# A third, shared PSUM bank in rotation for the transposes, and one output buffer instead of two

## The diff under test

A function `next_ptb` hands out the banks for all groups of four transposes in turn: pT, pT2 and, as the third, pA read as bf16. Its waits and its reader notes go to pA itself, so that they are shared with the projections that use pA. A block has 16 such groups, so the rotation starts each block one bank further on. The second chunk's output no longer goes into kT_sb but, as the first chunk's does, into o_bf; the waits that went with kT_sb (`hk_done`) and the one on the earlier chunk's `v3_` are gone.

```diff
@@ -138,6 +138,7 @@
         pF = ps("pF", [128, 512])
         pT = ps("pT", [128, 1024], BF16)
         pT2 = ps("pT2", [128, 1024], BF16)
+        pA_bf = pA.bitcast(BF16)
 
         sem_names = ("XIN", "XIN2", "WIN", "WIN2", "WC", "OUT0", "OUT1", "T", "V", "S", "G")
         sems = {n: es.enter_context(nc.semaphore(n)) for n in sem_names}
@@ -274,13 +275,16 @@
             wgate[nm] = cast_val[last]
             return wgate[nm]
 
-        def ptb(lane):
-            return (pT, pT2)[lane]
+        trb = [0]
+
+        def next_ptb():
+            lane = trb[0] % 3
+            trb[0] += 1
+            return (pT, pT2, pA_bf)[lane], (pT, pT2, pA)[lane]
         pC_free = [0]
         scT_free = [0]
         krelu_free = [0]
-        obf_free = [0, 0]
-        v3_prev = [0]
+        obf_free = [0]
         xnbf_free = [0]
         kactT_free = [0]
         xnT_ready = [(0, 0)]
@@ -347,10 +351,10 @@
             xn_done = p0_state["xn_done"]
             for j in (0, 1):
                 for r in range(2):
-                    bank = ptb(r)
+                    bank, bpar = next_ptb()
                     for ii in range(4):
                         i = r * 4 + ii
-                        w = ([xn_done, CONSTS] + bank_gates(bank)) if ii == 0 else ()
+                        w = ([xn_done, CONSTS] + bank_gates(bpar)) if ii == 0 else ()
                         tr(bank[:, ii * 128:(ii + 1) * 128],
                            xn_bf[:, j * 1024 + i * 128: j * 1024 + i * 128 + 128],
                            identb[:], waits=w, inc="T" if ii == 3 else None)
@@ -361,13 +365,13 @@
                             out=d, in_=b[:, 0:512].rearrange("p (a b) -> p a b", a=4)),
                            waits=[("T", tdone), ("T", kactT_free[0]),
                                   ("S", p0_state["scr_done"])], inc="V")
-                        reader(bank, "V")
+                        reader(bpar, "V")
                     else:
                         em("scalar", lambda e, d=dst, b=bank: e.copy(
                             out=d, in_=b[:, 0:512].rearrange("p (a b) -> p a b", a=4)),
                            waits=[("T", tdone), ("T", kactT_free[0]),
                                   ("S", p0_state["scr_done"])], inc="S")
-                        reader(bank, "S")
+                        reader(bpar, "S")
             xnbf_free[0] = val("T")
             xnT_ready[0] = (val("V"), val("S"))
 
@@ -647,9 +651,9 @@
                waits=[("V", val("V"))], inc="V")
             nms_done = val("V")
 
-            bank = ptb(0)
-            for h in range(4):
-                w = bank_gates(bank) if h == 0 else ()
+            bank, bpar = next_ptb()
+            for h in range(4):
+                w = bank_gates(bpar) if h == 0 else ()
                 tr(bank[0:64, h * 128:(h + 1) * 128],
                    Sp_sb[:, j * 256 + h * 64: j * 256 + h * 64 + 64], identb[:],
                    waits=w, inc="T" if h == 3 else None)
@@ -665,10 +669,10 @@
             sme_done = val("S")
 
             for half in range(2):
-                bank = ptb(1 - half)
+                bank, bpar = next_ptb()
                 for ii in range(4):
                     i = half * 4 + ii
-                    w = bank_gates(bank) if ii == 0 else ()
+                    w = bank_gates(bpar) if ii == 0 else ()
                     tr(bank[:, ii * 128:(ii + 1) * 128],
                        k_sb[:, i * 256 + j * 128: i * 256 + j * 128 + 128], identb[:],
                        waits=w, inc="T" if ii == 3 else None)
@@ -687,16 +691,16 @@
                waits=[("V", val("V"))], inc="V")
             pt_done = val("V")
 
-            bank = ptb(1)
-            for h in range(4):
-                w = (bank_gates(bank) + [("V", pt_done)]) if h == 0 else ()
+            bank, bpar = next_ptb()
+            for h in range(4):
+                w = (bank_gates(bpar) + [("V", pt_done)]) if h == 0 else ()
                 tr(bank[0:64, h * 128:(h + 1) * 128], Pt_sb[:, h * 64:(h + 1) * 64], identb[:],
                    waits=w, inc="T" if h == 3 else None)
             tdone = val("T")
             em("vector", lambda e, b=bank: e.tensor_copy(out=PtT_sb[0:64, 0:512],
                                                          in_=b[0:64, 0:512]),
                waits=[("T", tdone)], inc="V")
-            reader(bank, "V")
+            reader(bpar, "V")
             ptT_done = val("V")
 
             for h in range(4):
@@ -773,7 +777,6 @@
                        start=True, stop=True, waits=w,
                        inc="T" if (h == 3 and ii == 1) else None)
             hk_done = val("T")
-            st["hk_done"] = hk_done
             if first:
                 em("vector", lambda e: e.tensor_copy(out=hk_sb[:], in_=pF[:, 0:512]),
                    waits=[("T", hk_done), ("V", val("V"))])
@@ -799,14 +802,10 @@
             spp_done, letc_done = st["spp_done"], st["letc_done"]
             rs4, v2_, v3_, sc4 = st["rs4"], st["v2_"], st["v3_"], st["sc4"]
 
-            ob = (o_bf, kT_sb)[par]
-            w0 = [("T", oD_done), ("T", obf_free[par])]
-            if par == 1:
-                w0.append(("T", st["hk_done"]))
-            em("scalar", lambda e, ob=ob: e.copy(out=ob[:, 0:512], in_=pD[:, 0:512]),
-               waits=w0, inc="S")
+            em("scalar", lambda e: e.copy(out=o_bf[:, 0:512], in_=pD[:, 0:512]),
+               waits=[("T", oD_done), ("T", obf_free[0])], inc="S")
             reader(pD, "S")
-            em("scalar", lambda e, ob=ob: e.copy(out=ob[:, 512:1024], in_=pE[:, 0:512]),
+            em("scalar", lambda e: e.copy(out=o_bf[:, 512:1024], in_=pE[:, 0:512]),
                waits=[("T", o_done)], inc="S")
             reader(pE, "S")
             ocp_done = val("S")
@@ -844,11 +843,11 @@
 
             sq_hist = {}
             for h in range(4):
-                w = [("S", ocp_done), ("V", v3_prev[0])] if h == 0 else (
+                w = [("S", ocp_done)] if h == 0 else (
                     [("S", sq_hist[h - 2])] if h >= 2 else ())
-                em("scalar", lambda e, h=h, ob=ob: e.activation(
+                em("scalar", lambda e, h=h: e.activation(
                     out=sqs[:, (h % 2) * 256:(h % 2) * 256 + 256],
-                    in_=ob[:, h * 256:(h + 1) * 256], func=AF.Square,
+                    in_=o_bf[:, h * 256:(h + 1) * 256], func=AF.Square,
                     accum_out=ssq[:, h:h + 1]),
                    waits=w, inc="S" if h == 3 else None)
                 sq_hist[h] = val("S")
@@ -856,7 +855,6 @@
             em("vector", lambda e: e.tensor_tensor(out=v3_, in0=ssq[:], in1=v2_, op=ALU.mult),
                waits=[("S", sq_done), ("V", val("V"))], inc="V")
             v3_done = val("V")
-            v3_prev[0] = v3_done
             em("scalar", lambda e: e.activation(out=rstd4[:], in_=v3_, func=AF.Ln,
                                                 scale=1.0 / 256.0, bias=c_eps[:, 0:1]),
                waits=[("V", v3_done)])
@@ -869,9 +867,9 @@
             obf_pair = []
             for h in range(4):
                 w = [("V", val("V"))] if h == 0 else ()
-                em("vector", lambda e, h=h, ob=ob: e.tensor_scalar_mul(
-                    out=ob[:, h * 256:(h + 1) * 256],
-                    in0=ob[:, h * 256:(h + 1) * 256], scalar1=sc4[:, h:h + 1]),
+                em("vector", lambda e, h=h: e.tensor_scalar_mul(
+                    out=o_bf[:, h * 256:(h + 1) * 256],
+                    in0=o_bf[:, h * 256:(h + 1) * 256], scalar1=sc4[:, h:h + 1]),
                    waits=w, inc="V" if h % 2 == 1 else None)
                 if h % 2 == 1:
                     obf_pair.append(val("V"))
@@ -882,22 +880,21 @@
             c, first, par = st["c"], st["first"], st["par"]
             obf_pair = st["obf_pair"]
 
-            ob = (o_bf, kT_sb)[par]
             for r in range(2):
-                bank = ptb(r)
+                bank, bpar = next_ptb()
                 for ii in range(4):
                     i = r * 4 + ii
-                    w = (bank_gates(bank) + [("V", obf_pair[r])]) if ii == 0 else ()
-                    tr(bank[:, ii * 128:(ii + 1) * 128], ob[:, i * 128:(i + 1) * 128],
+                    w = (bank_gates(bpar) + [("V", obf_pair[r])]) if ii == 0 else ()
+                    tr(bank[:, ii * 128:(ii + 1) * 128], o_bf[:, i * 128:(i + 1) * 128],
                        identb[:], waits=w, inc="T" if ii == 3 else None)
                 tdone = val("T")
                 em("scalar", lambda e, r=r, b=bank, j=j: e.copy(
                     out=oT_sb[:, j * 1024 + r * 512: j * 1024 + (r + 1) * 512],
                     in_=b[:, 0:512]),
                    waits=[("T", tdone)], inc="S")
-                reader(bank, "S")
+                reader(bpar, "S")
             oT_done = val("S")
-            obf_free[par] = val("T")
+            obf_free[0] = val("T")
 
             for h2 in range(2):
                 bank = (pC, pF)[h2]
```

## The computation

```python
xn = layernorm(x)                       # x: [8, 4096, 1024] float32, one batch per core
# gated slot attention on xn: H = 4 heads, K = V = 256, M = 64 slots
q, k = silu(xn @ Wq), silu(xn @ Wk);  v = xn @ Wv
f = log_sigmoid(xn @ Wf) / 8;  s = 1 - exp(f)
# step over t:
hk = hk * exp(f) + outer(k, s);  p = softmax((q / 16) @ hk)
hv = hv * exp(f) + outer(s, v);  o = p @ hv
attn = (o * rsqrt(mean(o * o) + eps) * g_norm_w) @ Wo
# channel mix on xn
xr, xk = mu * xn + (1 - mu) * xn_prev   # mu_r, mu_k
ffn = sigmoid(xr @ W_r.T) * (square(relu(xk @ W_k.T)) @ W_v.T)
out = x + attn + ffn
```

## Where the time went without the edit

| | before |
|---|---|
| time, median of 2 runs | 1887.04 us (1886.3 to 1887.78) |
| the profiled execution's own time | 1886.41 us |
| its span on the slowest core (core 2) | 1884.8 us |
| spans of the cores | 1879.2 to 1884.8 us |
| mean granted TensorE clock, by core | 0.765 to 0.770 |
| TensorE (PE) matmuls busy | 1287.2 us, 68% |
| VectorE (DVE) busy | 788.8 us, 42% |
| ScalarE (ACT) busy | 510.4 us, 27% |
| GpSimd (POOL) busy | 81.8 us, 4% |
| chain that ended last, by engine | PE 53%, DVE 21%, ACT 10%, issue 7%, DMA 5% |

### Profiler output for the unedited kernel

The page is one execution under the profiler, slowest core; times in us unless marked ns, Lnnn a source line. Parts: engine busy times, 40 slices in busy tenths (PEclk is TensorE's granted clock), DMA queues, the critical chain, the costliest instruction groups (busy, mean ns, idle before and its releaser), DMA issues.

```text
span 1884.8 us, 22958 instructions; the slowest of 8 cores (1879.2 to 1884.8 us)
## 1 busy us (share of the span) xinstructions
PE 1287.2 (68%) x8172; PEld 778.9 (41%) x8172; DVE 788.8 (42%) x1825; ACT 510.4 (27%) x1105; POOL 81.8 (4%) x112
## 2 busy tenths in 40 slices
PE   2406595866859586685958677595867759586774
PEld 1303263534426354442625344362534436253442
DVE  2335435354343535434343543434354343435433
ACT  1102232322223232322323232232323223232322
POOL 1000000000000000000000000000000000000000
PEclk9757596877859687785968778696867859587786
DMA  5870000000000000000000000000000000000000
GB/s 172 258 245 23 11 13 34 12 23 23 23 12 12 34 12 23 23 23 12 12 34 12 23 23 23 12 12 34 12 23 23 23 12 12 34 13 23 23 1 23
DMA packets 19135, 65.76 MB, mean 35 GB/s; under 512 B 2256, under 2 KB 3664, under 8 KB 19024
## 3 DMA queue, kind: packets, MB, share of 16 engines
q0 software_dynamic: 12736, 47.19, 7.0%
q1 hardware_dynamic: 6288, 17.12, 2.9%
HBM read 47.52 MB, written 16.78 MB: 34 GB/s over the span
## 4 chain that ended last, share of the span: by engine, by line
PE 53%; DVE 21%; ACT 10%; issue 7%; DMA 5%; DVEq 1%; SPq 0%; ACTq 0%; POOL 0%; POOLq 0%
PE pB L167 17%; PE pA L167 15%; PE pC L167 8%; PE pF L167 4%; PE pD L167 3%; DVE hv L834 3%; PE pE L167 3%; PE pT L172 2%; DVE lnscr L297 2%; ACT xn_bf L894 2%; DVE fstage L584 1%; DVE tmp L579 1%; DVE hv_bf L839 1%; ACT L501 1%; ACT L390 1%
## 5 line engine op out<-in xcount | busy, mean ns | idle before, releaser
L167 PE MATMUL pC<-wo_sb,xn_bf 128*128 128x512 bf16 x256 | 111.7, 614 | 28.4 <-ACT xn_bf L894 28.4
L662 ACT ACTIVATE t_l<-t_e,t_linv 128x256 f32<-128x256 f32 x32 | 16.2, 507 | 384.8 <-DVE t_linv L645 384.8
L167 PE MATMUL pA<-wrt_sb,fstage 128*128 128x512 bf16 x256 | 62.2, 387 | 67.0 <-DVE xtail L469 67.0
L172 PE MATMUL pT<-identb_sb,xn_bf 128*128 128x128 bf16 x256 | 32.4, 306 | 90.1 <-DVE xnT L360 48.6
L167 PE MATMUL pD<-v_sb,spp 128*64 128x256 bf16 x64 | 19.6, 410 | 97.2 <-ACT kT_sb L806 97.2
L493 DVE TENSOR_TENSOR Am_sb<-pD,mask_sb 128x512 bf16<-128x512 f32 x16 | 11.1, 691 | 179.0 <-PE pD L167 178.9
L508 DVE CAST l_hi<-t_l 128x512 bf16<-128x512 f32 x16 | 6.8, 427 | 182.0 <-ACT t_l L504 182.0
L913 DVE TENSOR_TENSOR ob<-pC,fstage 128x512 f32<-128x512 f32 x32 | 22.1, 692 | 137.3 <-PE pC L167 137.3
L167 PE MATMUL pA<-wvt_sb,xnT 128*128 128x512 bf16 x256 | 60.4, 378 | 25.6 <-DVE xnT L535 17.8
L894 ACT COPY xn_bf<-pT 128x512 bf16<-128x512 bf16 x64 | 34.5, 588 | 157.7 <-PE pT L172 157.5
L167 PE MATMUL pA<-xnT,wq_sb 128*128 128x256 bf16 x512 | 62.7, 277 | 18.3 <-DVE wq_sb L260 12.5
(11 more groups left out here) (169 smaller groups left out, 2656.2 us busy)
## 6 DMA issues: line engine op xcount, KB each, us to landing
out<-ob POOLq DMA_DIRECT2D x32, 512.0 KB, 2.9
xb<-x POOLq DMA_DIRECT2D x30, 512.0 KB, 4.2
stage<-wq POOLq DMA_DIRECT2D x2, 1024.0 KB, 7.9
fstage<-wq SPq DMA_DIRECT2D x2, 1024.0 KB, 8.0
fstage<-wk SPq DMA_DIRECT2D x2, 1024.0 KB, 6.4
stage<-wk POOLq DMA_DIRECT2D x2, 1024.0 KB, 5.8
fstage<-wv SPq DMA_DIRECT2D x2, 1024.0 KB, 7.0
stage<-wv POOLq DMA_DIRECT2D x2, 1024.0 KB, 6.6
```

The costliest lines, as they stand in the source:

```text
L167: e.matmul(out=o, lhsT=l, rhs=r, start=st, stop=sp),
L172: lambda e, o=out_ap, i=in_ap, d=ident: e.transpose(out=o, in_=i, identity=d),
L662: em("scalar", lambda e: e.activation(out=sm_e, in_=sm_lg, func=AF.Exp, scale=SCALE, bias=nmS4[:, 0:1]), waits=[("V", nms_done)], inc="S")
```

## Timing with the edit

Run time stayed within half a per cent, down by 0.41%.

| | before | after |
|---|---|---|
| time, median | 1887.36 us (8 runs, 1886.3 to 1888.89) | 1879.68 us (9 runs) |
| ratio after to before | | 0.9959, 95% interval 0.9948 to 0.997 |
| the profiled execution's own time | 1886.41 us | 1879.19 us |
| its span, slowest core | 1884.8 us (core 2) | 1877.6 us (core 3) |
| spans of the cores | 1879.2 to 1884.8 us | 1871.7 to 1877.6 us |

The change makes the kernel faster by 7.7 us, 0.4%. Some single runs, one of the nine after, fell in a state of the chip in which one die's cores ran at a lower clock; the medians in this document count them, and the ratios and their intervals leave them out. Busy times hardly moved: the gain is waiting time. The granted clock fell a little, and that is the first sign that something was given back.

A forecast was written before the change was run, and what follows sets the result against it. No engine is full: a chain of small VectorE, ScalarE and TensorE steps sets the time, with TensorE waiting on transpose banks. 0.7 us at 15 seams, about 11 us, and almost nothing elsewhere gave 1876 us, range 1866 to 1886.

The forecast's parts named there:

- The term for the seam: Seam between two 256-token blocks: a third bank starts the output's transposes earlier, 0.7 us at each of 15 seams, about 11 us.
- The k transposes: Second group in each 128-token chunk: 52.8 us of waiting for ST_sb goes, worth almost nothing because Pt_sb waits follow.
- The single output buffer: Second chunk's output copy: one buffer instead of two costs nothing, since ScalarE's order already puts it behind the freeing transposes.
- the slower output projection: TensorE meets the output projection colder, pF (435 ns) slows to pC's 614 ns; a fifth of 39 us, gain lost: 1895 us.

## Review

### Why the prediction was right, and what it missed

The prediction was 1876 us, a gain of 11 us; the kernel took 1879.68 us, a gain of 7.7 us. The direction, the place and the wait that goes away were right; the sum was too large because one term was left out. A second term, for the wait itself, was somewhat too small and hid part of that error, and how much of the saving reached the end was decided by two late rises of the clock in the kernel before, which the prediction did not look at. That the number came as near as 3.7 us is in part luck.

- **The main cause.** At each seam between two blocks, four groups of transposes into xnT and two of the output shared two PSUM banks, and TensorE waited for VectorE's copies between them. With the third bank the time from the first copy to the output projection (Wo) fell from 3.75 to 2.90 us, as a mean over 15 seams and on all eight cores. With the third bank at these six groups alone, everything else as before, the kernel took 1879.08 us (ratio to before 0.9947, interval 0.9931 to 0.9963), the same as with the whole change.
- **The term for the seam**, 0.7 us and 11 us in all, was mis-sized a little: it measured 0.85 us and 12.8 us. In the seam read closely the output's first group started 0.94 us after the first copy, where the prediction had 1.1 us.
- **The k transposes.** The prediction gave their 52.8 us of waiting for ST_sb no value, because the softmax chain behind it keeps its length. That held: in the changed kernel the waits for Pt_sb had grown from 34.4 to 92.8 us, and with the bank at the k transposes alone the kernel took 1887.22 us against 1888.19 us before (ratio 0.999, interval 0.9971 to 1.0009).
- **The single output buffer** was said to cost nothing. Alone it gave a ratio to before of 1.0, interval 0.998 to 1.0021 (medians 1889.28 and 1888.19 us), and the lengths of the stages at the seam stayed as before.
- **The term left out.** The prediction added the 0.7 us as if each arrived at the end of the kernel. It named the slower output projection, with a fifth of a 39 us gap, only as the way to a slower kernel. It is in fact part of the likely case, and of about that size: the Wo matmuls took 9.1 us longer (pC 614 to 625 ns, pF 435 to 465 ns). TensorE enters Wo at 1.2 GHz, and in the two middle blocks read closely the clock rises to 2.4 GHz 2.6 and 2.9 us into it before, but 4.2 us into it after, because Wo starts earlier and the rise does not. In six successive blocks about 6.2 us were saved ahead of Wo and the blocks together took 655.37 instead of 655.50 us.
- **Where the net gain comes from.** At two of 15 seams, on every core, the kernel before began Wo too late for the usual rise and met one only 5.6 to 6.0 us into it; on the slowest core those two blocks took 111.4 us. With the third bank no seam did. From the rise at the first seam to the rise at the last the slowest core took 1536.00 us before and 1529.17 us after, 6.83 us less, against 7.2 us between the two whole spans. Between two rises that were not late a block took 109.2 us in both kernels.
- **What was ruled out.** It is not the pulled-forward transposes or the bank that make Wo slower. With both kept and one VectorE multiplication (0.55 us) put ahead of the copies, the Wo runs went back to the 5.8 and 5.35 us of before, and the time was 1884.1 us, 4.4 us more for 8.2 us of added work; from the second seam to the last the added work cost nothing. With two (1.09 us) the time was 1895.39 us, 15.7 us more for 16.4 us added, and four to six of the 15 seams of each core had the late rise.
- **What held the clock down** was TensorE's wait ahead of Wo. With six unused matmuls in the 2.8 us wait there, the clock of the slowest core rose ahead of Wo at all 15 seams, fell back at about the start of the run in six of them, and the kernel took 1851.18 us.

Open is the 0.18 us between the logits and the first Wo run. It came in the two kernels that gained at the seam and not in the one with the bank at the k transposes alone, and one group of transposes ran there at the full clock; that the clock is all of it was only argued.

### What to carry to other kernels

When a saving ends at a stretch of matmuls that begins at the low clock, ask where in that stretch the clock rises: what is saved ahead of the rise can be partly or wholly spent at half speed, and here six blocks kept their length to 0.13 us. Ask too which blocks meet the rise late, for there a small saving decides whether a block takes 111.4 or 109.2 us. Compare block lengths and the duration of the same matmuls, not only the wait that was removed. A wait that only passes to the next releaser (52.8 us here) is worth nothing, and a wait of a few microseconds ahead of dense matmuls may be worth more filled than shortened: here the filling took off a further 28.5 us, after 7.7 us for the third bank.

### What the runs showed of the hardware

- The rises of the granted clock in the Wo run at the seams came 109.22 us apart before and 109.23 us apart after, though the changed kernel had about 1.03 us less to do in each block ahead of its Wo runs. Adding 0.55 us of VectorE work to each block left six blocks at 655.13 us, against 655.37 us without it.
- The rise came 2.6 to 3.8 us into Wo or 5.6 to 6.0 us into it in the kernel before, and nothing in between, at 15 seams on each of eight cores. A start of Wo that misses its rise is dear: the run then took 6.3 to 6.6 us instead of 4.9 to 5.5 us, and two such starts were 6.83 us over the whole kernel.
- 90 more matmuls (37.9 us of TensorE time) made the kernel 28.5 us faster. The clock then rose ahead of Wo at all 15 seams of the slowest core and stayed up through the run in 9 of them; on the six cores whose record has all 16 matmuls of a run, such a run took 3.61 us, against 5.66 us in the kernel without them.
